# Split output products, joint clamp and reciprocal, earlier epsilon products in the tail of a Mamba and FP4 block

### Which function is being tuned?

```python
x = x + layernorm(attn(layernorm(x)))          # attn: x is (4, 512, 128)
x = x + layernorm(ffn(layernorm(x)))

# attn ends in
y = y * silu(z)                                # y from the selective scan, 256 wide
y = y @ out_proj_w                             # 256 -> 128
y = y * (y @ srw_w + srw_b)
return residual + res_scale * y

# ffn, with blocks of 16 along the last dimension
def fp4_quant_dequant(x):
    scale = max(max(abs(block)) / 6, 1e-12)
    return nearest_fp4(block / scale) * scale
def fp4_linear(x, w): return fp4_quant_dequant(x) @ fp4_quant_dequant(w).T
gate, up = fp4_linear(x, w_gate), fp4_linear(x, w_up)      # 128 -> 352
return fp4_linear(silu(gate) * up, w_down)                  # 352 -> 128
```

### What was edited?

The output products of a row tile are made in two halves of 128 columns, each in a PSUM bank of its own, with a semaphore step each; the copy waits for the first half, the multiply for the second as well. The bias row is put into the second half alone. In the second quantisation the clamp and the reciprocal are taken once for both tiles, after both hh products and both reductions. The epsilon products for the last norm stand ahead of the last transposes, which wait for the scales of their own tile alone; two groups of fillers (2 and 4) are gone, and the down products of tile 0 use another bank.

```diff
--- before.py
+++ after.py
@@ -9,7 +9,7 @@
 
 AHEAD = 4
 
-WARM = (56, 2, 4, 14, 2, 4)
+WARM = (56, 2, 4, 14)
 
 QUART = 4
 VEC_C = (5, 7, 9, 11, 13)
@@ -64,9 +64,9 @@
     DECAY, TURNED = (4, 5), (7, 6)
     BANK = {("hnT", 0): 4, ("hnT", 1): 5, ("sq", 0): 6, ("sq", 1): 7, ("xin", 0, 0): 2, ("xin", 0, 1): 3, ("xin", 1, 0): 4,
             ("xin", 1, 1): 6, "z": 5, ("xp", 0): 1, ("dp", 0): 2, ("xp", 1): 3, ("dp", 1): 4, "bc": 7, "duT": 6,
-            "wM": 1, "oT": 2, "oc": 2, "w0": 3, "w1": 3, "w2": 2, ("sb", 0): 1, ("sb", 1): 3,
+            "wM": 1, "oT": 2, "oc": 2, "w0": 3, "w1": 3, "w2": 2, ("sa", 0): 7, ("sa", 1): 5, ("sb", 0): 1, ("sb", 1): 3,
             "hfqT": 3, "scT": 4, "lift": 5, ("sc2T", 0): 4, ("sc2T", 1): 1, ("g", 0): 2, ("up", 0): 5, ("g", 1): 6, ("up", 1): 7,
-            ("hqT", 0): 2, ("hqT2", 0): 3, ("hqT", 1): 4, ("hqT2", 1): 5, ("down", 0): 1, ("down", 1): 0}
+            ("hqT", 0): 2, ("hqT2", 0): 3, ("hqT", 1): 4, ("hqT2", 1): 5, ("down", 0): 7, ("down", 1): 0}
 
     ctx = ExitStack()
     with ctx:
@@ -476,8 +476,8 @@
 
             nc.scalar.preload_act_table_set("silu_and_others")
             for j in range(C):
-                act.wait_ge(S["ot_ready"], j + 1)
-                nc.scalar.activation(y2s[:, j], bank[BANK["sb", j]][:, 0:DM], ACT.Copy).then_inc(S["y2s_ready"], 1)
+                act.wait_ge(S["ot_ready"], 2 * j + 1)
+                nc.scalar.activation(y2s[:, j], bank[BANK["sa", j]][:, 0:DM], ACT.Copy).then_inc(S["y2s_ready"], 1)
             for j in range(C):
                 act.wait_ge(S["mv4"], j + 1)
                 nc.scalar.activation(zc[:, j], z1[:, j], ACT.Identity, bias=mv345[:, j, 1, 0:1],
@@ -714,15 +714,17 @@
                         pe.wait_ge(S["start_ready"], NS // QUART)
                     else:
                         pe.wait_ge(S["wT_read"], 2)
-                    nc.tensor.matmul(bank[BANK["sb", j]][:, 0:2 * DM], ones[:, 0:P], srb[:, :], start=True, stop=False)
+                    nc.tensor.matmul(bank[BANK["sb", j]][:, 0:DM], ones[:, 0:P], srb[:, DM:2 * DM], start=True, stop=False)
 
             pe.wait_ge(S["outsr_ready"], 1)
             for j in range(C):
                 pe.wait_ge(S["yg_ready"], j + 1)
-                for dt in range(DT):
-                    last = nc.tensor.matmul(bank[BANK["sb", j]][:, 0:2 * DM], yg[:, j, dt], outboth[:, dt],
-                                            start=False, stop=(dt == DT - 1))
-                last.then_inc(S["ot_ready"], 1)
+                for part in ("sa", "sb"):
+                    cols = slice(0, DM) if part == "sa" else slice(DM, 2 * DM)
+                    for dt in range(DT):
+                        last = nc.tensor.matmul(bank[BANK[part, j]][:, 0:DM], yg[:, j, dt], outboth[:, dt, cols],
+                                                start=(part == "sa" and dt == 0), stop=(dt == DT - 1))
+                    last.then_inc(S["ot_ready"], 1)
 
             def turned_input():
                 pe.wait_ge(S["low_ready"], 1)
@@ -762,20 +764,17 @@
             turned_scales(0)
             warm(Y, WARM[3])
             turned_scales(1)
-            warm(Y, WARM[4])
-            pe.wait_ge(S["sc2T_read"], C)
-            for j in range(C):
-                if j == 1:
-                    warm(Y, WARM[5])
+            pe.wait_ge(S["epsr_ready"], 1)
+            for j in range(C):
+                nc.tensor.matmul(bank[BANK["down", j]][:, DM:DM + 1], ones[:, 0:P], epsr[:, :], start=True, stop=True)
+            for j in range(C):
+                pe.wait_ge(S["sc2T_read"], j + 1)
                 pe.wait_ge(S["low2_ready"], j + 1)
                 for i, (f, m) in enumerate(FT[:-1]):
                     last = transposed(bank[BANK["hqT", j]][:, i * P:(i + 1) * P], hht[:, j, f:f + m])
                 last.then_inc(S["hqT_ready"], 1)
                 f, m = FT[-1]
                 transposed(bank[BANK["hqT2", j]][0:m, 0:P], hht[:, j, f:f + m]).then_inc(S["hqT2_ready"], 1)
-            pe.wait_ge(S["epsr_ready"], 1)
-            for j in range(C):
-                nc.tensor.matmul(bank[BANK["down", j]][:, DM:DM + 1], ones[:, 0:P], epsr[:, :], start=True, stop=True)
             for j in range(C):
                 for i, (f, m) in enumerate(FT):
                     if i == 0:
@@ -936,9 +935,9 @@
                 nc.vector.tensor_tensor(yg[:, j], bank[Y].rearrange("p (k t) -> p k t", k=DT)[:, :, tile(j)],
                                         zs[:, :, tile(j)], ALU.mult).then_inc(S["yg_ready"], 1)
             for j in range(C):
-                dve.wait_ge(S["ot_ready"], j + 1)
+                dve.wait_ge(S["ot_ready"], 2 * j + 2)
                 dve.wait_ge(S["y2s_ready"], j + 1)
-                nc.vector.tensor_tensor(y3[:, j], bank[BANK["sb", j]][:, DM:2 * DM], y2s[:, j], ALU.mult).then_inc(S["y3_ready"], 1)
+                nc.vector.tensor_tensor(y3[:, j], bank[BANK["sb", j]][:, 0:DM], y2s[:, j], ALU.mult).then_inc(S["y3_ready"], 1)
                 dve.wait_ge(S["y3_ready"], j + 1)
                 dve.wait_ge(S["h0_ready"], j + 1)
                 nc.vector.scalar_tensor_tensor(res[:, j], y3[:, j], rsc[:, 0:1], h0[:, j], ALU.mult,
@@ -984,10 +983,11 @@
                 dve.wait_ge(S["ud_ready"], j + 1)
                 nc.vector.tensor_reduce(amax2[:, j], blocks(hh[:, j]), AX.X, ALU.max,
                                         apply_absolute_value=True).then_inc(S["am2_ready"], 1)
-                dve.wait_ge(S["am2_ready"], j + 1)
-                link(nc.vector.tensor_scalar(recip2[:, j], amax2[:, j], NUDGE / 6.0, LEAST * NUDGE, ALU.mult, ALU.max))
-                nc.vector.reciprocal(recip2[:, j], recip2[:, j]).then_inc(S["recip2_ready"], 1)
-                dve.wait_ge(S["recip2_ready"], j + 1)
+            dve.wait_ge(S["am2_ready"], C)
+            link(nc.vector.tensor_scalar(flat(recip2), flat(amax2), NUDGE / 6.0, LEAST * NUDGE, ALU.mult, ALU.max))
+            nc.vector.reciprocal(flat(recip2), flat(recip2)).then_inc(S["recip2_ready"], 1)
+            dve.wait_ge(S["recip2_ready"], 1)
+            for j in range(C):
                 nc.vector.tensor_tensor(blocks(hhx[:, j]), blocks(hh[:, j]), spread(recip2[:, j]),
                                         ALU.mult).then_inc(S["xn2_ready"], 1)
             for j in range(C):
```

### What does the profiler show before the change?

How to read it: one execution, slowest core, us unless ns; L and a number is a source line. 1 busy time by engine, 2 the same in 40 slices (tenths; PEclk the granted TensorE clock), 3 DMA queues, 4 the chain that set the end, 5 groups by cost and what they waited for, 6 DMA issues and landing times.

```text
span 87.1 us, 1746 instructions; the slowest of 8 cores (85.9 to 87.1 us)
## 1 busy us (share of the span) xinstructions
PE 73.4 (84%) x619; PEld 59.7 (69%) x619; DVE 65.1 (75%) x150; ACT 52.0 (60%) x117; POOL 54.4 (62%) x71
## 2 busy tenths in 40 slices
PE   2993999999989989395899999999799967868940
PEld 2982888556756967273779989779599944466930
DVE  2158559689997999694999999996459772799520
ACT  0842286676699759979979887886620322244030
POOL 6137997000799999999999999920005694362050
PEclk9999999999999999999999999999999999999999
DMA  0979100000368356500000000000000000000002
GB/s 13 173 113 295 51 0 0 0 8 8 89 162 204 105 176 127 115 0 0 4 8 0 0 0 0 0 0 8 0 0 0 0 0 0 0 4 0 8 0 60
DMA packets 3805, 3.76 MB, mean 43 GB/s; under 512 B 506, under 2 KB 2772, under 8 KB 3796
## 3 DMA queue, kind: packets, MB, share of 16 engines
q1 hardware_dynamic: 3236, 3.17, 14.3%
q10 hardware_dynamic: 560, 0.48, 3.3%
HBM read 3.50 MB, written 0.15 MB: 42 GB/s over the span
## 4 chain that ended last, share of the span: by engine, by line
PE 52%; DVE 14%; ACT 13%; POOL 7%; issue 6%; DMA 5%; POOLq 1%; ACTq 1%; DVEq 0%
PE bank L510 27%; PE bank L594 6%; DMA xs<-in_x 5%; ACT bank L424 4%; DVE hs L906 4%; ACT E L416 4%; ACT hc L432 3%; PE bank L607 2%; PE bank L553 2%; PE bank L544 2%; PE bank L536 2%; POOL sc L349 2%; POOL rs L344 2%; POOL sc L358 2%; DVE E L221 1%
## 5 line engine op out<-in xcount | busy, mean ns | idle before, releaser
L510 PE MATMUL bank<-ident 128*128 128x128 f32 x181 | 26.5, 290 | 4.5 <-ACT hc L432 2.8
L510 PEld LDWEIGHTS bank<-ident 128*128 128x128 f32 x181 | 21.9, 149 | 8.3 <-ACT hc L432 4.6
L906 DVE TENSOR_TENSOR_SCAN hs<-bank,h0T,dB 128x256 f32<-128x256 f32 x32 | 21.8, 731 | 0.8 <-ACT bank L424 0.5
L323 POOL TENSOR_TENSOR dB<-du,Bbc 128x512 f32<-128x512 f32 x16 | 20.2, 1274 | 0.0
L424 ACT ACTIVATE bank<-delta,negA 128x256 f32<-128x256 f32 x32 | 14.1, 478 | 3.6 <-DVE hs L906 3.6
L221 POOL TENSOR_TENSOR E<-E,duT 128x512 f32<-128x512 f32 x8 | 10.2, 1274 | 0.0
L416 ACT ACTIVATE E<-bank 128x512 f32<-128x512 f32 x16 | 9.0, 599 | 1.8 <-PE bank L594 1.8
L510 PE MATMUL bank<-ident,hs 128*128 128x128 f32 x64 | 9.7, 274 | 0.0
L510 PE MATMUL bank<-ident,hc 128*128 128x128 f32 x64 | 9.4, 273 | 0.0
L432 ACT ACTIVATE hc<-bank,Ct 128x256 f32<-128x256 f32 x21 | 8.8, 470 | 0.8 <-PE bank L510 0.8
L594 PE MATMUL bank<-diagA,rest 64*128 64x256 f32 x64 | 8.8, 399 | 0.3 <-ACT E L416 0.3
(11 more groups left out here) (156 smaller groups left out, 120.2 us busy)
## 6 DMA issues: line engine op xcount, KB each, us to landing
Bbc<-b_rows SPq DMA_DIRECT2D x7, 256.0 KB, 3.8
head<-in_head ACTq DMA_DIRECT2D x1, 320.0 KB, 6.2
Bbc<-b_rows SPq DMA_DIRECT2D x2, 128.0 KB, 3.8
wraw<-in_w_down SPq DMA_DIRECT2D x1, 176.0 KB, 5.4
xs<-in_x SPq DMA_DIRECT2D x1, 128.0 KB, 3.2
xs<-in_x ACTq DMA_DIRECT2D x1, 128.0 KB, 4.6
wraw<-in_w_gate SPq DMA_DIRECT2D x1, 128.0 KB, 5.2
wraw<-in_w_up SPq DMA_DIRECT2D x1, 128.0 KB, 5.0
```

The source lines that it names most:

```text
L323: nc.gpsimd.tensor_tensor(dB[:, state % HR], du1[:, :, :], row, ALU.mult).then_inc(S["dB_ready"], 1)
L510: return nc.tensor.matmul(out, src, ident[0:m, 0:m], start=start, stop=stop, is_transpose=True)
L906: nc.vector.tensor_tensor_scan(hs[:, state % HSR, dt], bank[DECAY[state % 2]][:, dt * W:(dt + 1) * W], dB[:, state % HR, dt], h0T[:, q, dt ...
```

### How long did it take before?

| | before |
|---|---|
| time, median of 3 runs | 88.59 us (88.39 to 88.68) |
| profiled execution | 88.85 us, span 87.1 us |
| busy in the span | PE 73.4, PEld 59.7, DVE 65.1, ACT 52.0, POOL 54.4 us |
| the tail, first yg product to last out_sb | 61.84 to 85.08 us |
| granted clock of TensorE, mean of core 3 | 1.000 |

### What was predicted before the run?

The change acts in the tail, where two row tiles pass through all engines in turn and no engine is full. Gains of 0.3 and 1.0 us, less about 0.1, gave 88.6 - 1.2 = 87.4 us, range 86.9 to 88.1.

### Did it help?

New time over old: 0.9862, so faster.

| | before | after |
|---|---|---|
| time, median | 88.61 us (88.39 to 88.68, 4 runs) | 87.51 us (87.36 to 87.56, 4 runs) |
| ratio | | 0.9862 (95% interval 0.9844 to 0.988) |
| span of the slowest core in the profile | 87.1 us | 85.7 us |
| tail, start of the first yg step to start of the last out_sb step, all cores | 22.86 to 22.89 us | 21.57 to 21.59 us |
| last lowering pass ends, from the first yg step | 18.71 to 18.73 us | 18.34 to 18.38 us |

A forecast was written before the change was run, and what follows sets the result against it.

The forecast's parts named there:

- TensorE's end: Last transposes and down products: transposes wait for the first scales copy only, down products start near 81.0 instead of 81.98; 1.0 us.
- Output products in halves: Output products in the tail: the copy starts after four 128-column instructions, the first multiply near 63.6 instead of 63.93; 0.3 us saved.
- Narrower products wait on weight loads: Matmuls made narrower by the change: waiting on weight loads takes about 0.1 us off the gain.
- Second hh product 0.98 us earlier, turned scales 0.17 us earlier: Second quantisation: product moves from 76.43 to about 75.45; TensorE, behind 14 fillers, gains only its 0.17 us wait for scales.
- Last lowering pass: VectorE, second quantisation: the pass ends near 80.4 instead of 80.57, though tile 0's normalised rows come about 1.2 us later.
- the path to a slower kernel: Kernel's end: six fewer fillers drop the clock to 1.2 GHz, some 2.6 us take twice as long, 90.0 us; slower 0.04.

### Why was the prediction right, and which step of it failed?

The kernel became 1.1 us faster, 88.61 to 87.51 us. The prediction was 87.4 us, range 86.9 to 88.1. The main cause is the order of TensorE's work at the very end. The epsilon products, 0.60 us, stood between the last transposes and the down products, where TensorE had nothing else to run; now they run while VectorE still rounds the last rows. With the new order of TensorE's end as the only change (epsilon products ahead, a wait for each tile's own scales, six fillers fewer) the tail, from the first yg step (VectorE's product ahead of the output products) to the last output step, fell from 22.87 to 21.95 us. With the epsilon products alone put back into the changed kernel it rose from 21.58 to 22.23 us, so they are 0.65 of the 1.29 us gained; six fillers put back cost 0.17 us. The output products in halves give another 0.35 us, and the joint clamp next to nothing (0.02). The wait for each tile's own scales was not tried by itself; 0.92 - 0.65 - 0.17 leaves about 0.1 us for it and for what the parts do together.

The forecast gain was 0.3 us for the halves and 1.0 for TensorE's end, less 0.1 for narrow products. The runs gave 0.35 and 0.92 us, and no such cost. The size of each main term is close; that the sum is closer still is partly luck, since the misses have opposite signs.

**Output products in halves: right, slightly too small.** Forecast 0.3 us, because ScalarE's copy of the first half runs under the product of the second. Measured alone: the first multiply 0.35 us earlier, tail 0.35 us shorter, ratio 0.9963 (0.994 to 0.9986). The Trainium skill, "PSUM — Partial Sum Buffer", section "PSUM bank collisions raise a hardware error", says that TensorE writing and ScalarE reading one bank in the same partitions at once is an error. By that rule the second bank is what allows the overlap. The trace agrees as far as it goes: it shows the copy from 63.15 to 63.43 while TensorE's products run on, and no run put both in one bank.

**Narrower products wait on weight loads: no such cost.** The forecast took 0.1 us off the gain for this, and no run shows the term. The sixteen instructions take 2.02 us where the eight wide ones took 1.97, and what comes behind them is paced by VectorE's chain for tile 0, so nothing is lost; alone, the halves moved the end by the full 0.35 us.

**Second hh product 0.98 us earlier, turned scales 0.17 us earlier: right.** With the joint clamp the second hh product (gate times up, tile 1) starts at 75.19 us; with clamp and reciprocal per tile and all else the same it starts 0.9 us later (76.08 us). GpSimd's two scale passes run almost back to back, 2.87 us for both from 75.17. But 14 fillers stand ahead of the products in which TensorE turns the second tile's scales, and kept almost all of this from it: ScalarE's copy of the turned scales came 0.15 us earlier (79.12 us against 79.26), and 0.18 us earlier, from the first yg step, where the joint clamp was the only change.

**Last lowering pass (VectorE's last rounding pass) about 0.17 us earlier through the joint clamp: wrong.** The joint clamp and reciprocal did not bring it forward at all. In the changed kernel with clamp and reciprocal per tile again, VectorE's first rounding pass started at 78.16 and its last at 79.70 us, exactly as with the joint form, and the tail was 21.60 us against 21.58 us. The prediction was right that the normalised rows of tile 0 come later and that VectorE then waits for ScalarE's Abs pass on them. The failed step is the size of that delay: 1.2 us was forecast, and 1.45 us measured (77.10 us against 75.64, first yg steps 0.01 us apart). The second hh product and the reduction alone put the clamp 1.19 us later (76.29 against 75.10). The rest is the longer pair: the clamp of 44 columns took 0.31 us, where 22 columns take 0.18, and the reciprocal 0.43 where 22 take 0.29, 0.27 us in all, for which the forecast 1.2 us has no room. The joint pair does save 2 x (0.18 + 0.29) - (0.31 + 0.43) = 0.20 us of VectorE's busy time, but it could not use it: both tiles now come before ScalarE's first Abs pass, which ends at 78.13, while VectorE had been free at 78.06. Alone in the kernel before, the clamp did give 0.16 us, by another way: tile 1's scales were copied earlier, and the first transposes waited for that copy. In the new order they wait for tile 0's copy only, so in company the clamp is worth 0.02 us.

**TensorE's end: right.** The down products were forecast 0.98 us earlier without the share of the halves; from the first yg step they start at 18.86 us instead of 20.13, 1.27 us less, and 1.27 - 0.35 = 0.92 us. That it is so near is partly luck, as two errors offset each other: the second set of transposes starts 0.2 us later than forecast, 0.15 us of it the lowering pass above, and the down products follow its start after 0.35 us, not 0.5.

**The clock: the path to a slower kernel was not taken.** It asked for the granted clock to fall with fewer fillers. The answer by stretches of the kernel after, core 4 (from and to us, length, busy of PE, PEld, DVE, ACT, POOL, clock, DMA share, GB/s):

```profile
74.00:80.00 6.00, 4.81 (x35) 3.85 (x33) 5.55 (x12) 2.29 (x7) 2.78 (x2) 1.00 0.02 4
80.00:84.00 4.00, 2.02 (x16) 1.77 (x15) 2.07 (x7) 0.74 (x4) 1.13 (x2) 1.00 0.01 2
```

TensorE was busy for 2.02 of the last 4 us (3.38 before) and kept 2.4 GHz, a clock of 1.00, to the end. On two other cores the clock read 0.93 and 0.88 from 82 to 84 us, when their TensorE had no work left. With six fillers more TensorE was busy for 2.73 of these 4 us, at 1.00 as well: in this place they bought no clock and cost 0.17 us.

### What carries over to other kernels?

Work that depends on nothing (a constant's product, a fill) belongs in front of the last wait of its engine, not behind it: at the end of a tail every such instruction counts in full. Joining two small operations saves busy time, but makes the first consumer wait for the later producer; look at which engine is waited for next before joining, and expect parts of a change that act on the same wait not to add up. Where the start of a stage varies by a microsecond between cores, time the stage from its own first instruction.

### What did the runs show of the hardware that was not expected?

The clamp grew from 0.18 to 0.31 us with 22 more columns. Its length is not the reason: the same operation on 70 columns, early in the same kernel and with GpSimd idle, takes 0.20 us on every core. The reciprocal beside it does grow with its columns, about 6.3 ns for each: 16, 22, 44 and 70 take 0.25, 0.29, 0.43 and 0.59 us.

```profile
21.43 0.20 DVE L864 TENSOR_SCALAR recip_w<-amax_w 128x70 f32<-128x70 f32 x1
21.66 0.59 DVE L865 RECIPROCAL recip_w<-recip_w 128x70 f32<-128x70 f32 x1
```

The clamp of 44 columns began at 76.29 inside GpSimd's first scale pass (75.17, 1.39 us long, so to 76.56) and ended at 76.60. The short forms began just before such a pass (75.10 against 75.15, 77.18 against 77.23). With the joint clamp alone in the kernel before, the same: clamp from 76.66 to 76.97, GpSimd's pass from 75.53 to about 76.92. That the clamp was held up by GpSimd, for some 0.1 us, is an inference from these times; no run moved GpSimd's pass away from it.

The Trainium skill, "SBUF — State Buffer", section "SBUF: two separate sides", says that VectorE and GpSimd share a pair of ports as an exclusive lock, taken by VectorE's operations in a 2-port mode, or with two SBUF inputs against a GpSimd operation that reads SBUF, and that the loser is blocked for the whole instruction of the other. The clamp's end 0.04 us behind GpSimd's pass fits that, though no trace shows which mode it ran in. The normalising product hhx has two SBUF inputs, GpSimd's scale pass reads SBUF, and it does not fit: it takes 0.53 us wholly inside GpSimd's pass. For it the measurement decides: no blocking here.

The two epsilon products, one column from one partition, show as four records and occupy TensorE for 0.60 us, 0.15 us each, as long as four transposes of 128 columns (0.60 us for the four fillers). From the first of the four to the next work it is 0.53 us (79.01 to 79.54), and 0.44 us for the four fillers (80.39 to 80.83). Here the cost went with the number of instructions and did not shrink with their columns.
